# Unsplit fp32 queries and keys at 32 columns a head in a two-attention transformer block on eight cores

**Profiler page.** The page is one execution under the profiler, slowest core; times in us unless marked ns, Lnnn a source line. Parts: engine busy times, 40 slices in busy tenths (PEclk is TensorE's granted clock), DMA queues, the critical chain, the costliest instruction groups (busy, mean ns, idle before and its releaser), DMA issues.

```text
span 405.6 us, 6892 instructions; the slowest of 8 cores (391.6 to 405.6 us)
## 1 busy us (share of the span) xinstructions
PE 351.9 (87%) x2513; PEld 224.3 (55%) x2513; DVE 231.6 (57%) x688; ACT 206.9 (51%) x417; POOL 84.5 (21%) x101
## 2 busy tenths in 40 slices
PE   0597898999999959959979799899999897999993
PEld 0562376665654545646657544566656445666672
DVE  0888986667588644546735605667676216542234
ACT  0528647877774436422523406488778534532220
POOL 0645871000001115230240358400000001000002
PEclk9989999999999988988989999999999999999997
DMA  7991003000070279984020040300002900421002
GB/s 184 272 140 3 0 0 107 2 2 2 2 205 29 54 155 189 357 258 141 2 58 2 0 103 3 102 2 2 2 2 80 179 8 1 105 78 47 0 2 78
DMA packets 30472, 29.99 MB, mean 74 GB/s; under 512 B 9760, under 2 KB 20512, under 8 KB 30176
## 3 DMA queue, kind: packets, MB, share of 16 engines
q1 hardware_dynamic: 30432, 29.47, 28.5%
HBM read 27.82 MB, written 1.64 MB: 73 GB/s over the span
## 4 chain that ended last, share of the span: by engine, by line
PE 48%; DVE 19%; ACT 9%; issue 8%; DMA 5%; POOL 4%; SPq 4%; PEldq 2%; DVEq 1%; PEld 0%; POOLq 0%; ACTq 0%
PE banks L1691 8%; PE banks L781 8%; PE banks L866 6%; PE banks L829 5%; DVE banks L1226 5%; PE banks L1717 4%; PE banks L845 3%; PE banks L895 3%; PE banks L813 3%; DMA next_w_first<-in_Wv_t 2%; DVE late_a L1206 2%; PEldq L165 2%; DMA gains_and_biases_b<-in_bo 1%; DMA wide<-in_down_q_t 1%; PE banks L1708 1%
## 5 line engine op out<-in xcount | busy, mean ns | idle before, releaser
L1691 PE MATMUL banks<-x_parts,gate_up_codes 128*128 128x384 f16 (+1 forms) x352 | 65.5, 330 | 0.0
L1051 ACT ACTIVATE qkv_or_probs<-banks 128x256 f32<-128x256 f32 (+1 forms) x128 | 55.7, 489 | 16.2 <-PE banks L829 14.5
L1226 DVE CUSTOM_DVE_ANT_0 banks<-banks,tri_a 128x384 f32<-128x384 f32 (+1 forms) x96 | 38.0, 456 | 19.4 <-PE banks L845 19.4
L1226 DVE CUSTOM_DVE_ANT_0 banks<-banks,tri_b 128x384 f32<-128x384 f32 (+1 forms) x96 | 38.0, 456 | 17.9 <-PE banks L845 17.9
L1691 PEld LDWEIGHTS banks<-x_parts,gate_up_codes 128*128 128x128 f16 (+1 forms) x352 | 32.5, 101 | 25.5 <-issue 5.5
L251 PE MATMUL banks<-ident 128*128 128x128 f32 x204 | 29.1, 302 | 12.4 <-issue 11.7
L775 PE MATMUL banks<-qkv_or_probs,x_parts 128*128 128x512 f16 x156 | 35.2, 380 | 3.8 <-POOL qkv_or_probs L1410 2.5
L251 PEld LDWEIGHTS banks<-ident 128*128 128x128 f32 x204 | 26.6, 157 | 14.2 <-issue 12.8
L775 PEld LDWEIGHTS banks<-qkv_or_probs,x_parts 128*128 128x128 f16 x156 | 14.8, 97 | 23.4 <-POOL qkv_or_probs L1410 3.7
L297 POOL TENSOR_TENSOR norm_stats<-norm_stats,minus_half 128x1 f32<-128x1 f32 x12 | 6.7, 559 | 97.1 <-DVE norm_stats L292 97.0
L1610 POOL TENSOR_SCALAR dn_first<-wide 128x512 fp32r<-128x512 int32 (+1 forms) x11 | 18.0, 1639 | 36.4 <-DMA wide<-in_down_q_t 20.0
(11 more groups left out here) (244 smaller groups left out, 788.0 us busy)
## 6 DMA issues: line engine op xcount, KB each, us to landing
wide<-in_down_q_t SPq DMA_DIRECT2D x20, 256.0 KB, 3.9
wide<-gate_up_b_parts SPq DMA_DIRECT2D x8, 352.0 KB, 5.9
wide<-in_gate_q_t SPq DMA_DIRECT2D x10, 256.0 KB, 4.4
wide<-in_up_q_t SPq DMA_DIRECT2D x10, 256.0 KB, 5.0
late_a<-in_Wqkv_t SPq DMA_DIRECT2D x2, 1024.0 KB, 9.8
late_a<-in_Wqkv_t SPq DMA_DIRECT2D x4, 256.0 KB, 6.4
late_a<-in_Wout_t SPq DMA_DIRECT2D x1, 1024.0 KB, 5.1
next_w_first<-in_Wq_t SPq DMA_DIRECT2D x1, 1024.0 KB, 9.0
```

Of the source, the lines that this page charges most:

```text
L1051: act.activation(probs[:, p % PROB_RING, h, o:o + w], room(("T", head_unit(p, part, h)))[:, 0:w], ACT.Exp).then_inc(p_ready, 1)
L1226: t = dve.tensor_tensor_reduce(out=src[:, o:o + w], in0=src[:, o:o + w], in1=tri[:, S - w:], scale=-1.0, scalar=BIG, op0=ALU.add, op1=ALU. ...
L1691: pe.matmul(dst[0:w, 0:W], gu[:, c, g, k, 0:w], xs[:, k, 0:W], start=(k == 0 and xs is x_hi), stop=False)
```

**Starting point.**

- time, median of 3 runs: 406.06 us (404.86 to 409.27)
- profiled execution: 407.95 us; span of its slowest core (core 2) 405.6 us
- spans of cores 0 to 7: 400.6, 393.5, 405.6, 396.4, 399.4, 391.6, 399.5, 394.1 us
- granted TensorE clock, by core: 0.969 to 0.980
- busy on core 2: PE, PEld, DVE, ACT, POOL: 351.9, 224.3, 231.6, 206.9, 84.5 us
- chain that ended last, core 2: PE 48%, DVE 19%, ACT 9%, issue 8%, DMA 5%, POOL 4%
- first transpose of `kp` on core 2: 60.5 us in attention a, 252.4 us in attention b
- last transpose of `qp` on core 2: 122.1 us in attention a, 316.5 us in attention b

**Computes.**

```python
# x: (4, 512, 512) fp32; 32 heads of 16; every stage adds to x
x = x + attn_a(layernorm(x))    # clip qkv to +-8, layernorm of q and of k with gain and bias, ALiBi, causal
x = x + ffn(layernorm(x))       # gate/up/down of 4-bit codes, 512 -> 1376 -> 512, low-rank part, silu
x = x + attn_b(layernorm(x))    # biases bq, bk, bv, bo, causal
x = x + ffn(layernorm(x))

# attn_a
qkv = clip(einsum('bsd,ed->bse', h, Wqkv), -8, 8)
q, k, v = split(qkv, [512, 1024])
q = layer_norm(q) * q_ln_w + q_ln_b ; k = layer_norm(k) * k_ln_w + k_ln_b
scores = einsum('bqhd,bkhd->bhqk', q, k) * 16 ** -0.5 + slopes * (key_pos - query_pos)
probs = softmax(where(causal, scores, -1e30))
out = einsum('bhqk,bkhd->bqhd', probs, v) @ Wout.T
# attn_b: q = h @ Wq.T + bq, k, v likewise; scores / 4, causal softmax, values, @ Wo.T + bo
```

**Patch.** Queries and keys are no longer split. A head takes 32 columns of `qp` and `kp` (16 values in fp32, the auxiliary columns, zeros), so that one transpose turns four heads; keys are turned in even steps, queries in odd ones, the queries with their maximum in even ones. `q1`, `q2` and `k_t` are fp32, and a head's product uses 32 rows of the array: pair p takes one half of a quad's four row groups and the turned pair p - 3 the other half, their products issued in turn, block by block. LAG is 3, and the attention has 21 steps in place of 20. Gains and biases of queries and keys are no longer broadcast: they are loaded as rows of heads, transposed into columns, and applied as scale and bias of the ScalarE copies that read the turned tiles. In attention a one VectorE instruction a unit centres, scales and packs; the fp32r parts, their subtractions and the identity transposes before the first step go; the low part of the query weights moves from GpSimd to VectorE. In attention b ScalarE packs queries and keys straight from the projection's bank.

```diff
--- before.py
+++ after.py
@@ -397,29 +397,34 @@
             QUADS = H // 4
             PAIRS = H // 2
             HW = 2 * HD
-            ROWS = 64
-            AUX = 3 * HD
-            NEG_MAX = AUX + 4
-            LAG = 2
+            ROWS = 2 * HD
+            HALF_ARRAY = P // 2
+            AUX = HD
+            NEG_MAX = AUX + 2
+            LAG = 3
             WARM = (2, 20, 10, 8, 9, 3)
-            STEPS = PAIRS + 4
+            STEPS = PAIRS + 5
...
-                ("gains_and_biases", [P, 4, D], F32), ("stats", [P, 160], F32),
+                *([("biases", [P, 2, D], F32)] if is_b else []),
+                ("head_rows", [2 * QUADS, 2, P], F32), ("head_columns", [P, 2, 2 * QUADS], F32), ("stats", [P, 160], F32),
                 *([] if is_b else
-                  [("slopes", [P, H], F32), ("slope_times_pos", [P, NT, H], F32), ("tiny", [P, TABLE], F32)]))
-            kp = wide[:].rearrange("p (i h d) -> p i h d", i=NT, h=H)
+                  [("slopes", [P, H], F32), ("tiny", [P, TABLE], F32)]))
+            kp = wide[:, 0:NT * H * ROWS].rearrange("p (i h d) -> p i h d", i=NT, h=H)
...
+                per_head = [(0, 1, a["bq"]), (1, 1, a["bk"])]
...
+                per_head = [(0, 0, a["q_ln_w"]), (1, 0, a["k_ln_w"]), (0, 1, a["q_ln_b"]), (1, 1, a["k_ln_b"])]
...
-                def next_pair(s):
-                    return s + 1 if s + 1 < PAIRS else None
-
-                def maxed_pair(s):
-                    return s - 1 if 1 <= s <= PAIRS else None
+                def next_keys(s):
+                    return s // 2 + 1 if s % 2 == 0 and s // 2 + 1 < QUADS else None
+
+                def next_queries(s):
+                    return s // 2 + 1 if s % 2 == 1 and s // 2 + 1 < QUADS else None
+
+                def maxed_quad(s):
+                    return s // 2 - 1 if s % 2 == 0 and 1 <= s // 2 <= QUADS else None
 
                 def starting(s):
-                    return s // 2 - 2 if s % 2 == 0 and 4 <= s < 4 + 2 * QUADS else None
+                    return (s - 5) // 2 if s % 2 == 1 and 5 <= s < 5 + 2 * QUADS else None
 
                 def ending(s):
-                    return (s - 5) // 2 if s % 2 == 1 and s >= 5 else None
+                    return (s - 6) // 2 if s % 2 == 0 and 6 <= s < 6 + 2 * QUADS else None
 
                 def sent_early(s):
...
+                    sp.wait_ge(head_rows_set, 2)
+                    for qk, n, src in per_head:
+                        sp.dma_start(head_rows[qk * QUADS:(qk + 1) * QUADS, n, :].rearrange("n (h d) -> n h d", h=4)[:, :, 0:HD],
+                                     src.rearrange("(n h d) -> n h d", n=QUADS, h=4)).then_inc(head_rows_in, 16)
...
-                    def turn(dst, src, tiles, p, done):
+                    def turn(dst, src, tiles, n, done):
                         for i in range(tiles):
                             t = pe.transpose(dst[:, i * P:(i + 1) * P],
-                                             src[:, i, 2 * p:2 * p + 2, :].rearrange("p h d -> p (h d)"), ident[:])
+                                             src[:, i, 4 * n:4 * n + 4, :].rearrange("p h d -> p (h d)"), ident[:])
                         t.then_inc(done, 1)
 
-                    def turn_k(p):
-                        dst = take_turn(("k", p))
-                        if p == 0:
-                            pe.wait_ge(qk_ready, QK if is_b else QK - 2)
-                            if not is_b:
-                                pe.wait_ge(last_qk_ready, 2)
+                    def turn_head_rows():
+                        pe.wait_ge(head_rows_in, 16 * len(per_head))
+                        if is_b:
+                            pe.wait_ge(head_rows_set, 2)
+                        for n in range(2):
+                            t = pe.transpose(PV_BANK[:, 3 * P + n * 2 * QUADS:3 * P + (n + 1) * 2 * QUADS],
+                                             head_rows[:, n, :], ident[0:2 * QUADS, 0:2 * QUADS])
+                        t.then_inc(head_rows_turned, 1)
+
...
+                    def head_rows_of(p):
+
+                        return [slice((2 * (p % 2) + h) * ROWS, (2 * (p % 2) + h + 1) * ROWS) for h in range(2)]
+
+                    def products(p, part, turned):
+
+                        score_blocks = scores.rows[part] if p is not None else []
+                        turned_blocks = scores.cols[part] if turned is not None else []
                         if part == 0 and turned is not None:
-                            pe.wait_ge(q2_ready, turned + 1)
-                        if turned is not None:
-                            for at, (j, o, w) in enumerate(scores.cols[part]):
-                                last = at == len(scores.cols[part]) - 1
-                                for h, hs in enumerate(halves):
-                                    t = pe.matmul(room(("T", head_unit(turned, part, h)))[:, o:o + w],
-                                                  k_t[hs, turned % K_RING, j * P:(j + 1) * P],
-                                                  q2[hs, turned % 2, QW - w:QW], start=False, stop=last,
-                                                  skip_group_check=True)
-                                    if last:
-                                        t.then_inc(t_ready, 1)
-
-                    def score_products(p, part):
+                            pe.wait_ge(q2_ready, turned // 2 + 1)
                         if part == 0 and p is not None:
-                            pe.wait_ge(q1_ready, p + 1)
-                            pe.wait_ge(k_ready, p + 1)
+                            pe.wait_ge(q1_ready, p // 2 + 1)
+                            pe.wait_ge(k_ready, p // 2 + 1)
                         if p is not None:
                             for h in range(2):
                                 wait_until_free(("S", head_unit(p, part, h)))
-                            for at, (i, o, w) in enumerate(scores.rows[part]):
-                                for h, hs in enumerate(halves):
+                        for at in range(max(len(score_blocks), len(turned_blocks))):
+                            if at < len(turned_blocks):
+                                j, o, w = turned_blocks[at]
+                                for h, hs in enumerate(head_rows_of(turned)):
+                                    n = turned // 2
+                                    t = pe.matmul(room(("T", head_unit(turned, part, h)))[:, o:o + w],
+                                                  k_t[hs, n % K_RING, j * P:(j + 1) * P], q2[hs, n % 2, QW - w:QW],
+                                                  start=False, stop=at == len(turned_blocks) - 1, skip_group_check=True)
+                                    if at == len(turned_blocks) - 1:
+                                        t.then_inc(t_ready, 1)
+                            if at < len(score_blocks):
+                                i, o, w = score_blocks[at]
+                                for h, hs in enumerate(head_rows_of(p)):
+                                    n = p // 2
                                     t = pe.matmul(room(("S", head_unit(p, part, h)))[:, o:o + w],
-                                                  q1[hs, p % 2, i * P:(i + 1) * P], k_t[hs, p % K_RING, 0:w],
+                                                  q1[hs, n % 2, i * P:(i + 1) * P], k_t[hs, n % K_RING, 0:w],
                                                   start=(at == 0), stop=True, skip_group_check=True)
-                                    if at == len(scores.rows[part]) - 1:
+                                    if at == len(score_blocks) - 1:
                                         t.then_inc(s_ready, 1)
 
...
                             if 0 in now:
                                 if ending(s) is not None:
-                                    values(ending(s), tuple(range(1, KEYS)))
-                                if next_pair(s) is not None:
-                                    turn_k(next_pair(s))
-                            if 1 in now and next_pair(s) is not None:
-                                turn_q(next_pair(s))
-                            if 2 in now and maxed_pair(s) is not None:
-                                turn_q_with_max(maxed_pair(s))
-                            if 3 in now:
+                                    values(ending(s), tuple(range(SPLIT, KEYS)))
+                                if next_keys(s) is not None:
+                                    turn_k(next_keys(s))
+                                if next_queries(s) is not None:
+                                    turn_q(next_queries(s))
+                            if 1 in now:
+                                if PARTS == 1 and p is not None:
+                                    keep_warm(pe, FILLER_BANK, WARM[4] if turned is None else WARM[5])
+                                if maxed_quad(s) is not None:
+                                    turn_q_with_max(maxed_quad(s))
```

(167 more changed lines are left out.)

242 lines of the change are left out of this document (74 added, 168 removed).

**After the run.** New time over old: 1.0363, so slower.

The changed kernel takes 421.19 us (median of 4 runs, 420.04 to 422.81) against 405.52 us for the kernel before (median of 4): a ratio of 1.0363, with a 95% interval of 1.0309 to 1.0418. It is slower, and another kind of core is now the last. All ratios are taken between executions in which no die was slowed by a lower clock; one slowed execution of an experiment took 505.85 us. The odd cores went from 393.5, 396.4, 391.6 and 394.1 us to 415.6, 416.7, 418.2 and 416.7 us: 22.9 us more in the mean.

What follows compares the result with a forecast made beforehand. The prediction took TensorE to bound the steps of both attentions. Its terms, 21 - 3 + 5, gave 23 us less, of which it kept 21 for new waits: 385 us, 8 times in 10 within 373 to 400 us.

Steps and rivals of the forecast that it cites:

- TensorE bounds the steps, and four heads a transpose save 0.83 us a step: Steps of both attentions: TensorE busy 19.40 and 19.43 of 20 us; transposes, 1.65 us a step, halve, saving 0.83 us.
- The products grow from about 1.55 to 1.7 us a step: Score and turned products in fp32: about 1.7 us a step against about 1.55 us, so 0.15 us added.
- A step falls by 0.66 us, to 3.4 us: Steps of both attentions: from 4.06 us to about 3.4 us, over 16 steps 10.6 us less in each attention.
- The granted clock stays full in the steps: Steps of both attentions: busy times were read at the full granted clock, and no slowdown was priced.
- The added step gives back 1.5 us in each attention: Step that LAG adds to each attention: gives back about 1.5 us in each, 3 us in the sum.
- The start comes 4 us earlier in attention a, and 1 us is saved in attention b: Ahead of the first step: of 5.39 us of identity transposes, 4 us counted saved, plus 1 us in attention b.
- ScalarE loses about 0.7 us of copies a step: ScalarE in the steps: half its copies go, about 0.7 us a step, so it doesn't become the bound.
- The way to a slower kernel: Score products: row groups not side by side or weight loads serial, over 1 us more a step; about 415 us.

**Why the prediction was wrong.**

The forecast was 385 us; the time is 421.19 us, slower by 3.6% than the kernel before. The step that failed is what the fp32 products add to a step: 0.15 us in the forecast, 0.54 us measured. **The main cause is the second pass of the fp32 score products, with its weight load.** With the turned queries and keys rounded to fp32r and all else of the change kept, the kernel took 399.15 us: 22 us less than the changed kernel and 1.6% less than the kernel before (ratio 0.9838, 0.9773 to 0.9903). The rest of the change, taken together, is a gain, though only on the even cores (401.3 to 389.7 us in the mean; the odd ones went from 393.9 to 395.7 us). In that run the score and turned products take 0.75 us a step on an even core, in the changed kernel 1.72 us, and two steps take 6.48 us and 8.21 us.

Step by step:

- *TensorE bounds the steps, and four heads a transpose save 0.83 us a step.* Right about the bound on an even core: TensorE stays busy for 19.23 of 20 us with half of the transposes gone, since the products took the room. The saving was too large. It was half of three row lengths of 0.55 us, and these rows overlap; from start to start the three groups took 0.38, 0.42 and 0.38 us, so half of them is 0.59 us.
- *The products grow from about 1.55 to 1.7 us a step.* This is the term that failed most. The 1.7 us, taken from the fp32 product with the values, was good: 1.72 us. What the products took before was not: the 1.55 us stands above what the rows show from start to start, 0.73 and 0.45 us, 1.18 us a step (the lengths of these rows, which overlap, add up to 1.65 us). The growth is 0.54 us, not 0.15 us.
- *A step falls by 0.66 us, to 3.4 us.* The 4.06 us that it started from was right for steps in the middle of an attention: two took 8.12 us before. They take 8.21 us in the changed kernel, 4.10 us each. With both sizes put right the sum is 0.54 - 0.59, a fall of 0.05 us; the step grew by 0.05 us. The 0.1 us between I did not isolate; TensorE's rows show short gaps of about 0.2 us that were not there before. With one pass in place of two a step takes 3.24 us. Over the 15 steps of score products in attention b, the first of which carry less, an even core took 57.4 us before and 59.4 us after, at full clock.
- *The granted clock stays full in the steps.* The forecast took this over from the kernel before. On the even cores it fell to 0.50 between 65 and 80 us in attention a, where it was 1.00 before, and the same 15 steps went from 57.4 to 63.1 us there: 3.7 us more than in attention b. With all turned products issued first, the two even cores that kept full clock from 65 to 80 us took 59.6 and 59.7 us for them, the two that fell took 63.1 and 63.4 us. The change takes out the 46 identity transposes ahead of these steps; that they had held the clock up is likely but not shown, as no run put them back.
- *The odd cores were left out of the sum.* They are the ones that end last now. They had 7 us in hand in the mean, but have four key tiles, three parts a step in attention a, and blocks of 512 columns. Their 15 steps of score products in attention a went from 85.7 to 98.0 us. TensorE there is idle for 6.9 of 50 us, where it was for 1.2; 5.6 us of it is a mask's wait for the exp, 0.8 us at a time. The wait is real but is not the main cause: it stood at 0.83 us in the kernel with one pass as well, which is faster than the kernel before, and exps cut to an eighth from the fourth pair on gave the odd cores 7.4 us in the changed kernel and 5.0 us in the kernel before.
- *The added step gives back 1.5 us in each attention.* Too small. From the last score product to the last turned one an even core needed 5.9 us before and 9.8 us after: 3.9 us more, in both attentions. On core 3 it is 3.5 us in attention a and 8.3 us in attention b (349.2 to 353.1 before, 359.9 to 372.1 after), where the last turned products run with a granted clock of 0.59 (363 to 373 us) and 16 of them take 2.08 us, where 16 took 1.16 us just before. With one pass this end of attention b still took 8.8 us on core 3, so most of the growth is not the second pass.
- *The start comes 4 us earlier in attention a, and 1 us is saved in attention b.* Too much for an even core and too little for an odd one: the first score product of attention a moved from 62.5 to 59.9 us on core 2 and from 68.6 to 60.9 us on core 3. Between the last product of attention a and the first of attention b, cores 0, 4 and 6 gained 3.0 to 4.4 us, core 2 9.2 us and core 3 1.4 us.
- *ScalarE loses about 0.7 us of copies a step.* Half right. The copies with gain and bias as operands take 0.676 to 0.687 us for 384 columns, where the plain ones took 0.475 to 0.491 us, so an even core saves about 0.4 us a step. The Trainium skill, page "ScalarE: Activation LUTs", section "What ACT_TABLE_LOAD costs", gives about 93 ns for each per-partition operand; two of them are 0.19 us by this estimate, and the 0.19 to 0.20 us measured here agrees. ScalarE wasn't the bound, so this cost little.
- *The way to a slower kernel: row groups that don't run side by side, or loads one after another, 415 us.* The price came near and the condition did not: turned and score products start 0.01 us apart, their products cost 0.54 us more a step and not over 1 us, and the kernel is slower all the same. So that the time lies near 415 us is luck. With the two passes put into the kernel before, on two halves of the array, it took 455.48 us; the changed layout earns back 34 us of that, and needed 50.

What I can add up for core 3, 20.3 us: first score product 7.7 us earlier; 12.3 us more in the scores of attention a and 3.5 us in its end; 1.4 us less between the attentions; 4.0 us and 8.3 us more in attention b; 1.3 us after it. How these split into passes and waits is shown only by the run with one pass, as a whole. Core 5, the last core, lost 26.6 us (391.6 to 418.2); its score products of attention a took 17.4 us longer, with a granted clock of 0.66 from 70 to 85 us.

**What to carry to other kernels.**

Price a change of data type in the product by what a whole part costs from start to start on the engine, before and after; lengths of overlapping rows make the old cost look too high, the growth of one term too small and the saving of another too large. Here four row groups in place of two bought back 1.29 of the 1.83 us a step that the second pass costs on an even core, so the rest of the saving had to come from elsewhere, and the transposes gave only about what was left. Do the sum for each kind of core: the one that isn't the slowest before can become so, and a pipeline one step deeper is paid at its end (3.9 us here on an even core in each attention), where the granted clock can be at its lower level too.

**What the runs showed of the hardware.**

- Matmuls on other row groups are recorded as starting ahead of ones issued earlier: with all turned products issued first, the score product of 384 columns started at 92.53 us and the turned one of 128 columns, issued before it, at 93.24 us, and the kernel took 423.35 us, beside 421.19 us. The Trainium skill, page "TensorE: Matmul & The Clock Gate", section "The mechanism", holds that matmuls start and end in program order. Here the recorded starts do not, and by this case the measurement decides.
- The Trainium skill, page "TensorE: Matmul & The Clock Gate", section "Measured speedup vs the span model", gives four row tiles of 512 columns a speedup of 3.07. In this case no kernel ran them one at a time; what the rows show is that four fp32 products of 512 columns, two passes each, took about 1.1 us together (92.45 us to 93.59 us, the end of the second pass, on core 3 of the changed kernel).
- The score and turned products of a step on an even core (blocks of 384, 256 and 128 columns, two heads each), from start to start at full clock: in one pass 1.18 us on two halves of the array and 0.75 us on four row groups; in two passes 3.01 us and 1.72 us.
- The granted clock was lower where TensorE had less to do. With one pass and no identity transposes, core 3 was busy for 3.22 us of the 5 us from 60 us on, and from 65 to 90 us it ran at a granted clock of 0.50, 1.2 GHz; over all eight cores the mean clock was 0.897 to 0.925, against 0.959 to 0.972 in the changed kernel and 0.969 to 0.987 in the kernel before with two passes. At 399.15 us it was still faster than both.
